# Moving the loads of a weight unit behind the stores and the context load in one DMA queue

**Trace summary.** How to read it: one execution, slowest core, us unless ns; L and a number is a source line. 1 busy time by engine, 2 the same in 40 slices (tenths; PEclk the granted TensorE clock), 3 DMA queues, 4 the chain that set the end, 5 groups by cost and what they waited for, 6 DMA issues and landing times. The chain is left out here.

```text
span 1256.2 us, 30380 instructions
## 1 busy us (share of the span) xinstructions
PE 1124.0 (89%) x8831; PEld 909.8 (72%) x8831; DVE 1039.6 (83%) x2469; ACT 918.5 (73%) x3601; POOL 748.0 (60%) x1132
## 2 busy tenths in 40 slices
PE   2689999978799999999999999998999999659992
PEld 2356666645688888888888888887887888559981
DVE  6689999987898888898898899888689888756664
ACT  3557777759899989989988998997888778223330
POOL 5368888867755665665566566565546787313331
PEclk8689999989999999999999999999999999879996
DMA  6555556531230330330230221122311000723326
GB/s 167 93 89 89 89 88 87 83 54 53 73 89 2 90 90 0 88 88 1 87 88 24 65 88 47 41 88 71 89 52 47 31 35 31 277 77 86 96 69 205
DMA packets 134167, 97.56 MB, mean 78 GB/s; under 512 B 54845, under 2 KB 127679, under 8 KB 134080
## 3 DMA queue, kind: packets, MB, share of 16 engines
q1 hardware_dynamic: 124528, 84.70, 27.7%
q0 software_dynamic: 3408, 8.45, 1.9%
q10 hardware_dynamic: 6144, 3.35, 0.9%
HBM read 55.02 MB, written 42.09 MB: 77 GB/s over the span
## 5 line engine op out<-in xcount | busy, mean ns | idle before, releaser
L1546 POOL TENSOR_TENSOR head_rstd<-head_rstd,minus_half 128x4 f32<-128x4 f32 x192 | 225.9, 1176 | 15.0
L1534 ACT ACTIVATE squares<-ps 128x128 bf16<-128x128 f32 x768 | 202.4, 285 | 42.2 <-PE ps L1497 34.8
L1497 PE MATMUL ps<-w_proj_in,xq 128*128 128x512 f16 (+1 forms) x1024 | 209.3, 327 | 5.9 <-ACT headsT L1570 5.3
L1626 POOL TENSOR_TENSOR prob<-prob,rinv 128x512 f32<-128x512 f32 x128 | 140.6, 1098 | 108.7 <-DVE rinv L1621 108.5
L1570 ACT ACTIVATE headsT<-ps,l_hln 128x256 f32<-128x256 f32 (+1 forms) x256 | 168.1, 690 | 30.3 <-PE ps L1561 30.3
L1613 ACT ACTIVATE prob<-ps,nmax 128x128 f32<-128x128 f32 x512 | 182.6, 391 | 9.7 <-DVE nmax L1604 8.3
L1534 ACT ACTIVATION_READ_ACCUMULATOR squares<-ps 128x1 f32 x768 | 165.2, 216 | 0.0
L1554 DVE TENSOR_TENSOR heads_n<-ps,head_rstd 128x512 f32<-128x512 f32 x192 | 131.3, 684 | 25.9 <-POOL head_rstd L1546 25.6
L1497 PEld LDWEIGHTS ps<-w_proj_in,xq 128*128 (+1 forms) x1024 | 99.9, 98 | 53.1 <-issue 8.5
L1597 PE MATMUL ps<-headsT 128*128 128x128 f32 x1024 | 137.0, 277 | 1.1 <-DVE probT L1642 0.4
L1544 POOL TENSOR_TENSOR head_rstd<-head_squares,l_head_eps 128x4 f32<-128x4 f32 x192 | 46.1, 240 | 151.9 <-ACT squares L1534 151.1
(11 more groups left out here) (320 smaller groups left out, 2588.1 us busy)
## 6 DMA issues: line engine op xcount, KB each, us to landing
slots<-blank_slot SPq DMA_DIRECT2D x12, 1554.0 KB, 8.5
halves<-half_made SPq DMA_DIRECT2D x32, 256.0 KB, 2.5
w_proj_in<-halves SPq DMA_DIRECT2D x16, 512.0 KB, 9.8
w_out_raw<-in_wprojT SPq DMA_DIRECT2D x8, 512.0 KB, 3.9
half_raw<-in_winT SPq DMA_DIRECT2D x16, 256.0 KB, 2.9
half_raw<-in_woutT SPq DMA_DIRECT2D x16, 256.0 KB, 3.1
taken<-slots SPq DMA_DIRECT2D x15, 259.0 KB, 3.4
q_rows<-q_parts SPq DMA_DIRECT2D x48, 64.0 KB
```

The lines of the kernel that those rows point to most:

```text
L1497: last = e.matmul(out, xq[:, k, which, slot_at], weights(k, hl, c0, n), start=(k == 0 and hl == 0), stop=(k == KD - 1 and hl == 1))
L1534: last = e.activation(squares[:, 4 * n + h, :], A[n][:, h * HD1:(h + 1) * HD1], ACT.Square, scale=HD1**-0.5, accum_out=hss[:, 4 * n + h:4 ...
L1546: e.tensor_tensor(hr[:, four], hr[:, four], t["half"][:, four], ALU.pow).then_inc(g_r[n].sem, 1)
L1626: e.tensor_tensor(prob[:, kind, :, :], prob[:, kind, :, :], spread(rinv[:, kind, :], P), ALU.mult).then_inc(g_p[kind].sem, 1)
```

**Timings so far.**

- time, median of 3: 1258.14 us (1256.67 to 1262.17)
- profiled execution: 1258.14 us, span 1256.2 us
- TensorE busy: 1124.0 us (89%)
- VectorE (DVE) busy: 1039.6 us (83%)
- ScalarE (ACT) busy: 918.5 us (73%)
- GpSimd (POOL) busy: 748.0 us (60%)
- DMA queue q1: 84.70 MB, 27.7% of 16 engines

**Computes.**

```python
x = x + tanh(g_xattn[0]) * L0_xattn(layernorm(x), ctx, masks, Wq, Wk, Wv, Wo)
x = x + tanh(g_ffn[0])   * L0_ffn(layernorm(x), w_up, w_down)
x = x + tanh(g_xattn[1]) * L1_xattn(layernorm(x), ctx, wq, wqx, wk, w_kv_x, wv, ...)   # head layernorms on q, qx, k, kx
x = x + tanh(g_ffn[1])   * L1_ffn(layernorm(x), Wr, Win, Wout)

def L0_xattn(X, ctx, ...):
    q, k, v = X @ Wq.T + bq, ctx @ Wk.T + bk, ctx @ Wv.T + bv      # 32 query heads of 8, 8 key heads
    w = softmax(mask(q @ k.T / sqrt(8)))
    return (w @ v) @ Wo.T + bo
```

**Change tried.** In the list of SyncE, `LW` moves from in front of `OUT` to the end, behind `CT++`. What each piece does, what it waits for and the lists of the other engines stay as they are. Unit 0 is still pulled to the second place of the queue.

```diff
@@ -290,7 +290,7 @@ ORDER0
-    "sync": "INS- ROW-- INT- LW OUT CT++",
+    "sync": "INS- ROW-- INT- OUT CT++ LW",
```

**After the run.** Run time went up by 1.2%.

The changed kernel took 1273.93 us (median; 1271.74 to 1276.14) against 1257.93 us before: 16.0 us more, a ratio of 1.0121 with a 95% interval of 1.0092 to 1.0151. The profiled execution took 1275.54 us, its span is 1273.5 us. The forecast was 1300 us with a range from 1278 to 1320: the direction was right, the size was 2.6 times too large, and the time lies outside the range.

The account below looks back on a forecast made before the run. VectorE was taken to bound the rounds of layer 0; 11 x 2.8 + 3 x 5 = 46 us, less some 4 us for earlier stores, gave 42 us more: 1300 us, 8 times in 10 between 1278 and 1320 us.

Parts of the forecast that it names:

- Where VectorE bounds: Rounds of layer 0: VectorE works in list order, busy 56.11 of 60 us, about 1.0 us idle per 15.6 us round.
- 14 rounds: Rounds of layer 0 that pay: unit 0 is loaded as before, the last unit has slack at the change of layers.
- The issue times: SyncE's queue: stores and context load from 210.18 to 213.12, unit loads from about 213.2, the last starting at 215.6.
- The landing: Last unit load lands 4.6 us after issue, at 220.2; VectorE wants it at 216.87, so stands still for 3.3 us.
- 11 later rounds: Rounds of layer 0 after the first three: each loses 2.8 us, the 3.3 us wait less 0.5 us absorbed.
- if the loads landed as fast as the context load: Alternative for the unit's landing: 2.5 us from issue, as the context load, making VectorE's wait 1.2 us.
- The first rounds: First three paying rounds: one-time loads stand ahead of the context load and now the unit; 5 us each.
- What absorbs: VectorE's rounds of layer 0: half of the idle time absorbs 0.5 us of each wait, leaving 2.8 us.
- What earlier stores give back: Stores of queries and keys, now ahead of the unit's loads: some 4 us taken off the summed loss.
- its strongest way to a faster kernel: Earlier stores feed the binding chain, units in time: 14 rounds each save 1.0 us, 1244 us; faster by over 0.5%: 0.03.

**Why the direction was right and the size wrong.**

The main cause of the measured 16.0 us is the one forecast: VectorE, which works in order and bounds most of the rounds of layer 0, stands still at the column sum of the weight unit (each round loads and sums one of 16) until that unit has landed, for 26.0 us in 13 waits where the kernel before has none. In one of the first rounds the queue itself costs time too, as told below. The table sets the waits beside the length of layer 0, which ends about where VectorE normalises the first head of layer 1. The last two columns are for sums 5 to 15 of 16 alone, behind the first rounds and with TensorE at a granted clock of 0.99 to 1.00: the waits at the sums, and how much longer than in the kernel before (158.3 us) the stretch takes. Each row is one profiled execution.

| kernel | waits at the sum, us | first head of layer 1, us | time against before, us | waits, sums 5 to 15, us | stretch longer by, us |
|---|---|---|---|---|---|
| before | 0 | 302.0 | | 0 | |
| changed | 26.0 | 319.2 | +16.0 | 11.7 | 7.8 |
| changed, sum waits for four loads of six | 16.9 | 315.5 | +13.9 | 5.2 | 3.5 |
| changed, only the first three units late | 13.5 | 312.1 | +8.8 | 0 | 0.9 |
| changed, first three units put back | 11.5 | 308.5 | +5.8 | 10.2 | 5.7 |
| changed, loads behind the stores but ahead of the context load | 7.7 | 308.4 | +7.5 | 4.2 | 1.4 |
| first three units put back, sum taken later | 0 | 308.5 | +7.2 | 0 | 6.1 |
| before, sum taken later | 0 | 308.5 | +4.3 | 0 | 4.0 |

Where the sum kept its place, the stretch grows with the waits, to within about 1 us. The last two rows, where it was moved, are long without any wait at the sum: the later place costs time of its own.

**Where VectorE bounds, right.** It was said that the loads had filled time in which SyncE would wait, and that behind the stores they would come too late for a sum that stands 6.7 us behind the keys. SyncE's wait for the keys grew from 4.6 to 36.4 us between 60 and 260 us, and the sum of the round shown waits, `[0.94 <-DMA unit_raw<-in_wvxT]`; 13 of the 16 sums wait so, for 0.77 to 4.95 us. The forecast had 14 rounds; the sum of the fifteenth unit did not wait.

**The issue times, right.** The forecast had the last load starting 5.4 us after the stores; in the changed kernel these are 216.60 and 211.00 us, 5.6 us apart.

**The landing, the step that failed.** The forecast took the 4.6 us from issue to landing of the last load out of the old order and carried it to the new place, right behind the context load. There it measured 2.0 us. So the 2.8 us that each of 11 later rounds was to lose, 31 us in all, were too many: sums 4 to 15 moved apart by 10.0 us. With 2.0 in the forecast's own working the unit would land at 217.6 us, 0.7 us behind the time at which VectorE wanted it, 216.87; the round shown measures 0.94. The median landing of this load is 4.4 to 4.7 us in every kernel that issues it behind the re-reads from the fourth unit on, and 1.9 to 2.0 us in every kernel that issues it behind the stores. So the 4.6 us belong to what lay ahead of it: in the old order six re-reads of queries and keys, 288 KB in all, are issued directly before the unit; 431 of the 669 packets from 206.9 to 210 us are under 512 B. Engine and DMA shares of the kernel before while it issues the unit behind the re-reads (the last two columns are the mean busy share of the 16 DMA engines and GB/s):

```profile
207.00:210.00 3.00, 2.57 (x23) 1.36 (x16) 2.83 (x11) 1.88 (x4) 1.76 (x6) 1.00 0.98 95
```

and of the changed kernel while it issues the unit:

```profile
214.20:217.00 2.80, 2.80 (x20) 1.27 (x20) 2.57 (x6) 1.50 (x3) 2.72 (x5) 1.00 0.58 176
```

The engines are 98% busy at 95 GB/s in the first and 58% busy at 176 GB/s in the second. By this the unit queued behind the re-reads. The Trainium skill, page "DMA: Bandwidth & Descriptors", section "Queues, rings and completion order", says that on each DMA engine the descriptors of a queue are consumed in order; the two landings agree with it, 4.6 and 2.0 us for the same load. Its section "Latency and other measured facts" puts the fixed cost of a DMA at about 2 us, and the 2.0 us here agree.

The forecast even named the case: if the loads landed as fast as the context load, 2.5 us, the wait would be 1.2 us. It was treated as an aside and not as the likelier case, though the new place is right beside that context load.

**The first rounds, oversized, with a path left out.** They were taken at 5 us for each of three, 15 us. The waits are of that size (4.95, 4.14, 3.76 us), but sums 1 to 4 moved apart by 8.0 us, because VectorE waits there for other things anyway: behind the first of these waits, the one for the scores of a batch fell from 4.86 to 2.60 us. Left out was that the unit's loads also put off the re-reads of queries and keys. At that place TensorE waits for 3.43 us for the re-reads where it waited for 0.66, and VectorE then for TensorE, so the re-reads and not the sum set this round back. With the loads put behind the stores and ahead of the context load, the same path set a later round back by 3.7 us. Left out, too, was TensorE: behind the third long wait it stands still for 3.23 us for a result that VectorE makes after its sum, its granted clock then falls from 1.00 (2.4 GHz) to 0.51 for 3 us, near its lower level (1.2 GHz), and its next 16 matmuls take 3.05 us where they took 1.95. That falls behind the fourth sum, into the 4.0 us by which sums 4 to 6 moved apart. How much of these 8.0 and 4.0 us each cause makes is not shown.

**What absorbs, right in kind.** It was said that 0.5 us of each wait would come out of idle time that the round had anyway. VectorE's waits for a layernorm factor from GpSimd, 4.0 us in 8 times, are down to 0.3 us in the changed kernel. From the fourth sum to the fifteenth, 13.1 us of waits made the rounds 10.0 us longer, so 0.3 us of each of the ten was absorbed; in all, 26.0 us of waits made layer 0 17.2 us longer.

**What earlier stores give back, not seen.** The forecast took off 4 us for it, and its strongest way to a faster kernel was that earlier stores feed the binding chain. In several rounds of the kernel before the stores did wait behind late loads (keys ready at 100.3, stores at 102.74 us), and in the changed kernel they do not (109.6 and 109.66). No kernel here was faster for it. From 100 to 260 us VectorE waited for scores once in either kernel, for about 1 us, so what reads the stores has slack there.

What stays open is how much of the rest, 7.5 us with the loads ahead of the context load, is the late re-reads and how much the small waits; no run took the one-time constants out of the queue. Taking the sum later in VectorE's round does not settle it: the new place alone cost 4.3 us, and between the two kernels that have it the new queue order took 3.0 us more, with overlapping intervals. TensorE's clock in the first rounds is not held fixed either: from 20 to 60 us it was granted 0.57 of full speed on average (0.50 is its lower level, 1.2 GHz) in the kernel before and in the changed one, 0.91 with only the first three units late, and 1.00 with the loads ahead of the context load. It hardly made these rounds long, since sums 1 to 4 lie 61.2 us apart with only the first three units late, and at the lower clock of the changed kernel 60.1 us.

**What to carry to other kernels.**

A time from issue to landing belongs to a place in the queue. Before a load is moved in a forecast, ask what lies directly ahead of it at the old and at the new place, and take the landing of a neighbour of the new place. Where an in-order engine bounds and a load has little slack, moving the load behind stores can turn the slack into a wait in every round. The first rounds, where one-time loads share the queue, have to be read one by one: here three of them held half of the loss, and in one of them the wait at the sum was not the one that ended last.

**What the hardware showed beside this.**

Single issues in SyncE's queue can take much longer than usual. In the kernel before, single loads of the unit took 1.0 to 1.8 us to issue in five rounds from 80 to 165 us (1.77 us at 98.91 us) where 0.4 us is usual. In the changed kernel no load of the unit takes more than 0.55 us, but the slow issues are not gone: they fall on other entries of the queue, as on the two stores of the keys, 2.81 us at 110.61 us where 1.31 is usual, and the unit behind them came later and VectorE's sum waited for 2.48 us. What holds an issue up is not shown. Busy DMA engines do not explain it alone: their share was 0.98 during the slow issue at 114.88 us of the kernel before, 0.59 during that at 82.81 us, and 0.36 during that of the changed kernel:

```profile
110.61:113.42 2.81, 2.72 (x20) 1.66 (x19) 2.78 (x7) 2.29 (x5) 2.73 (x5) 1.00 0.36 46
```
